# Graph layer with a routed feed-forward layer: expert weights loaded in three turns, split half a turn apart, and two orders of work changed

### What is the reference?

```python
def reference(x, src, dst, ...):
    x = x + gnn(layernorm(x), ...)          # 6250 nodes, D = 256, 100000 edges sorted by dst
    return x + ffn(layernorm(x)[None], ...)[0]

# gnn
t1 = feat @ W1
msg = t1[src] + feat[src] * feat[dst] @ W2
msg = msg / (sqrt(out_deg[src]) * sqrt(out_deg[dst]))[:, None]
agg = segment_sum(msg, dst)
embed = where(in_cnt > 0, t1 + agg, 0) + b
embed = leaky_relu(embed, 0.01)
embed = embed / max(norm(embed), 1e-12)

# ffn, HID = 1024, 8 experts
H = gelu(xf @ W1 + b1)
probs = softmax(H @ Wg + bg)
assign = argmax(probs)
out = sum over e of where(assign == e, probs[e] * (H @ Wd[e] + bd[e]), 0)
```

### What does the change do?

The weights are loaded in turns 0 to 2 (6, 6 and 4 pieces) in place of 0 to 3 (4 each), and the common scale is set after turn 3 in place of 4, so that the splits lie in turns 4 to 11, with the last copy back at the start of turn 12, in place of 5 to 12. Within a turn the splits are staggered: a piece whose high part ScalarE wrote at the end of a turn gets its low part on VectorE in the next turn, ahead of the second segment's edges; the other piece of the turn is split by VectorE after the norms and ahead of the fourth segment's edges. Before, one split stood ahead of the third segment's edges and one at the end of the turn. In turns before 12 the scatter of token rows stands behind the fourth segment's gathers and not ahead of them. In the closing turns ScalarE copies the transposed tokens ahead of the norms, TensorE transposes them ahead of the expert, and in the last of these VectorE splits the tokens ahead of the last selection, with TensorE's order as it was.

```diff
@@ -362,16 +362,16 @@
         STORES = [2 * len(range(q, NT // GC, 3)) for q in range(3)]
         GQ = 4
 
-        WD_LOAD = {0: (0, 1, 2, 3), 1: (6, 7, 8, 9), 2: (4, 5, 10, 11), 3: (12, 13, 14, 15)}
-        WD_ORDER = [q for i in sorted(WD_LOAD) for q in WD_LOAD[i]]
+        WD_LOAD = {0: (0, 1, 2, 3, 6, 7), 1: (8, 9, 10, 11, 12, 13), 2: (4, 5, 14, 15)}
+        WD_ORDER = [(q, i) for i in sorted(WD_LOAD) for q in WD_LOAD[i]]
         WD_SUM = max(WD_LOAD) + 1
         WD_PER = 2
 
         def wd_pieces(i):
             k = (i - WD_SUM - 1) * WD_PER
-            return range(k, min(k + WD_PER, WI)) if k >= 0 else range(0)
-
-        assert WD_SUM + 1 + -(-WI // WD_PER) <= LAG + 1
+            return [q if 0 <= q < WI else None for q in (k - 1, k, k + 1)]
+
+        assert WD_SUM + 1 + -(-WI // WD_PER) <= LAG
 
         def has(t):
             return 0 <= t < NT
@@ -598,10 +598,12 @@
                     scatter_out(j - 2)
                 if i < NI:
                     segment(i, 2)
-                if i < NI and has(i - 5):
+                if LAG <= i < NI:
                     scatter_tok(i - 5)
                 if i < NI:
                     segment(i, 3)
+                if i < LAG and has(i - 5):
+                    scatter_tok(i - 5)
             for j in range(J0 - 2, NJ):
                 scatter_out(j)
             for s in range(OB):
@@ -729,25 +731,26 @@
                     ins.then_inc(gelu2, 1)
 
             for i in range(LATE, NI):
-                t, pieces = i - LATE, list(wd_pieces(i))
+                t, (q0, q1, q2) = i - LATE, wd_pieces(i)
                 j = slot_at(i)
                 if j is not None and j > 0:
                     token_gelu(j - 1)
                 if has(t - 1):
                     tile_xt(t - 1)
                 tile_head(t + 1)
-                for q in pieces[0:1]:
-                    weights_high(q)
+                if q0 is not None:
+                    weights_back(q0)
+                if q1 is not None:
+                    weights_high(q1)
                 if has(t - 1):
                     tile_gelu(t - 1)
                 tile_norms(t)
                 if has(t - 2):
                     tile_exp(t - 2)
-                for q in pieces[0:1]:
-                    weights_back(q)
-                for q in pieces[1:2]:
-                    weights_high(q)
-                    weights_back(q)
+                if q1 is not None:
+                    weights_back(q1)
+                if q2 is not None:
+                    weights_high(q2)
                 if j is not None:
                     token_copy(j)
 
@@ -760,9 +763,9 @@
                     tile_head(t + 1)
                 if has(t - 1):
                     tile_gelu(t - 1)
+                token_copy(j)
                 if has(t):
                     tile_norms(t)
-                token_copy(j)
                 if has(t - 2):
                     tile_exp(t - 2)
 
@@ -1055,6 +1058,8 @@
                     half = slice(b * (KH * P // 2), (b + 1) * (KH * P // 2))
                     hi, lo = out_t[:, 0, half], out_t[:, 1, half]
                     dve.wait_ge(gelu2, 2 * j + b + 1)
+                    if j == 0:
+                        dve.wait_ge(wd_split, WI)
                     if b == 0 and j > 0:
                         dve.wait_ge(y_done, j - 1 if late(j) else j)
                     dve.tensor_scalar(hi, src_t[:, half], scale[:, 3:4], None, ALU.mult).then_inc(h_hi, 1)
@@ -1077,7 +1082,7 @@
                     .then_inc(o_ready, 1)
 
             def body(i):
-                t, j, pieces = i - LATE, slot_at(i), list(wd_pieces(i))
+                t, j, (q0, q1, q2) = i - LATE, slot_at(i), wd_pieces(i)
 
                 def edges(s):
                     n = i * PER + s
@@ -1094,6 +1099,8 @@
                     positions(t - 3)
                 if j is not None:
                     select(j)
+                if q0 is not None:
+                    wd_split_piece(q0)
                 edges(1)
                 if has(t - 2):
                     take_transposed(t - 2)
@@ -1101,27 +1108,26 @@
                     split(j - 1)
                 if has(t):
                     embedding(t, t == 0)
-                for q in pieces[0:1]:
-                    wd_split_piece(q)
                 edges(2)
                 if has(t - 2):
                     take_logits(t - 2)
                     choose(t - 2)
                 if has(t):
                     tile_norm(t)
+                if q1 is not None:
+                    wd_split_piece(q1)
                 edges(3)
                 if j is not None and j > 0:
                     finish(j - 1)
                 if has(t):
                     norm_low(t)
-                for q in pieces[1:2]:
-                    wd_split_piece(q)
 
             def closing(i):
                 t, j = i - LATE, slot_at(i)
                 if has(t - 3):
                     positions(t - 3)
                 if j == J0 - 1:
+                    split(j - 1)
                     select_last()
                 else:
                     select(j)
@@ -1131,7 +1137,8 @@
                     take_transposed(t - 2)
                 if has(t):
                     embedding(t, False)
-                split(j - 1)
+                if j < J0 - 1:
+                    split(j - 1)
                 if has(t - 2):
                     take_logits(t - 2)
                     choose(t - 2)
@@ -1141,8 +1148,8 @@
                 finish(j - 1)
 
             def wd_max_piece(k):
-                q = WD_ORDER[k]
-                dve.wait_ge(wd_in[k // 4], 4 * 16)
+                q, g = WD_ORDER[k]
+                dve.wait_ge(wd_in[g], len(WD_LOAD[g]) * 16)
                 dve.tensor_reduce(wmax[:, q:q + 1], big[:, q * WC * D:(q + 1) * WC * D], AX.X, ALU.max,
                                   apply_absolute_value=True).then_inc(wd_max, 1)
 
@@ -1449,10 +1456,13 @@
                     gates_back(t - 2)
                 if has(t - 1):
                     hidden(t - 1)
+                if j < J0 - 1:
+                    transpose_tok(j)
                 expert(j - 1)
                 if has(t - 2):
                     rank(t - 2)
-                transpose_tok(j)
+                if j == J0 - 1:
+                    transpose_tok(j)
                 hidden2(j)
 
             def sum_w1_maxima():
```

### What does the profiler show before the change?

The page is one execution under the profiler, slowest core; times in us unless marked ns, Lnnn a source line. Parts: engine busy times, 40 slices in busy tenths (PEclk is TensorE's granted clock), DMA queues, the critical chain, the costliest instruction groups (busy, mean ns, idle before and its releaser), DMA issues. The chain is left out here.

```text
span 1437.5 us, 36693 instructions
## 1 busy us (share of the span) xinstructions
PE 1027.6 (71%) x13187; PEld 911.4 (63%) x13187; DVE 887.2 (62%) x2998; ACT 810.6 (56%) x1863; POOL 905.6 (63%) x939
## 2 busy tenths in 40 slices
PE   6941366575748787777868787787877778776896
PEld 6940255464637676666767676676766767665795
DVE  9993555555555665756566565666656566655564
ACT  5882033656565665565655556556565655566463
POOL 6136776767675777777777777777777777501111
PEclk9999976766668898988888898988889898888898
DMA  7228663433343544445444544545454454411420
GB/s 217 61 93 276 194 188 103 115 113 109 114 119 104 144 135 142 145 129 149 132 144 131 146 141 130 150 128 148 131 146 138 137 151 126 129 41 55 113 81 9
DMA packets 101910, 185.32 MB, mean 129 GB/s; under 512 B 20857, under 2 KB 63444, under 8 KB 101732
## 3 DMA queue, kind: packets, MB, share of 16 engines
q0 software_dynamic: 44144, 121.81, 29.0%
q1 hardware_dynamic: 57588, 61.16, 14.5%
HBM read 155.11 MB, written 28.76 MB: 128 GB/s over the span
## 5 line engine op out<-in xcount | busy, mean ns | idle before, releaser
L550 POOL DMA_INDIRECT arena<-g_scratch,src_idx x782 | 752.6, 962 | 246.1 <-issue 228.5
L1286 PE MATMUL bkA<-tile_bufs,arena 128*128 128x64 f16 x3128 | 142.0, 204 | 253.9 <-DMA arena<-g_scratch,src_idx 207.4
L1286 PEld LDWEIGHTS bkA<-tile_bufs,arena 128*128 128x128 f16 x3128 | 124.5, 106 | 280.1 <-DMA arena<-g_scratch,src_idx 185.6
L917 DVE TENSOR_TENSOR accT<-bkA,accT 128x128 f32 x196 | 57.2, 292 | 288.0 <-PE bkA L1289 267.5
L1386 PE MATMUL bkH<-arena 128*128 128x128 f16 x2064 | 192.4, 282 | 57.6 <-ACT arena L716 57.6
L1386 PEld LDWEIGHTS bkH<-arena 128*128 128x128 f16 x2064 | 184.2, 133 | 65.5 <-ACT arena L716 65.5
L672 ACT ACTIVATE arena<-bkH,b_sb,inv 128x128 f32<-128x128 f32 x392 | 142.2, 471 | 136.0 <-PE bkH L1349 128.8
L727 ACT ACTIVATE accT<-bkH,b_sb,inv 128x128 f32<-128x128 f32 x344 | 128.2, 460 | 79.8 <-PE bkH L1386 79.6
L1399 PE MATMUL bkT<-big,arena 128*128 x1176 | 142.9, 279 | 26.5 <-DVE arena L1062 23.6
L1349 PEld LDWEIGHTS bkH<-arena 128*128 128x128 f16 x2352 | 144.9, 102 | 8.6 <-issue 2.5
L1349 PE MATMUL bkH<-arena 128*128 128x128 f16 x2352 | 148.2, 226 | 0.0
(11 more groups left out here) (256 smaller groups left out, 1810.7 us busy)
## 6 DMA issues: line engine op xcount, KB each, us to landing
arena<-g_scratch,src_idx POOLq DMA_INDIRECT x782
accT<-tok_scratch SPq DMA_DIRECT2D x42, 257.0 KB
big<-wd SPq DMA_DIRECT2D x16, 512.0 KB, 9.7
big<-x SPq DMA_DIRECT2D x6, 1024.0 KB, 10.1
xin<-x SPq DMA_DIRECT2D x48, 128.0 KB
tile_bufs<-x SPq DMA_DIRECT2D x48, 128.0 KB, 3.9
dstf<-bd SPq DMA_DIRECT2D x42, 128.0 KB
arena<-tok_scratch SPq DMA_DIRECT2D x14, 257.0 KB, 2.6
```

The source lines that it names most:

```text
L550: pool.indirect_dma_start(rows_h[:, s, j * 2 * D:(j + 1) * 2 * D], None, g_dram[:, :], bass.IndirectOffsetOnAxis(index, 0)).then_inc(done, 16)
L1286: mm(segp[s % 2][:, h, :], rows_h[:, s, at:at + P], woh[:, s % 2, j, :], start=j + a == 0, stop=j + a == nj)
```

### What were the times without the change?

| what | value |
|---|---|
| time, median of 3 runs (lowest to highest) | 1478.91 us (1438.9 to 1482.0) |
| profiled execution, its time and its span | 1439.28 us, 1437.5 us |
| PE busy | 1027.6 us (71%) |
| DVE busy | 887.2 us (62%) |
| ACT busy | 810.6 us (56%) |
| POOL (GpSimd) busy | 905.6 us (63%) |
| L550, gathers on POOL | 782, 962 ns each, 228.5 us of issue between them |
| L580, token scatters on POOL | 49, 1040 ns each, 100.0 us idle before them for the index |

### What was predicted before the run?

It took a VectorE, ScalarE and TensorE chain to bound the weight-splitting turns, and TensorE's token-copy wait to matter in closing turns. 21 + 3 + 9 = 33 us off 1439 gave some 1408; it said 1412, range 1396 to 1450 us.

### Faster or slower?

The edit saved 1.6% of the run time.

The changed kernel takes 1418.44 us (median of 4 executions, 1414.57 to 1453.19), the kernel before in the same comparison 1459.83 us (median of 4, 1438.9 to 1482.0). The ratio is 0.9843, with a 95% interval of 0.98 to 0.9885, so it is faster by 1.6%, some 22 us. The profiled execution took 1414.57 us, with a span of 1412.9 us.

What follows compares the result with a forecast made beforehand.

Steps and rivals of the forecast that it cites:

- a chain of 23.87 us through VectorE, ScalarE and TensorE: Turns that split weights: the chain should fall from 23.87 to 21.0 us, just under GpSimd's 21.3, making the turn GpSimd's.
- 2.6 us off each of eight turns, 21 us: Turns that split weights: with VectorE's 2.91 us wait gone, GpSimd's work sets the turn, saving 21 us.
- 3 us for the stalls at either end: Moved scatter no longer holds back gathers the same turn needs, and earlier scale may shorten the longest stall: 3 us.
- the earlier scale shortens the longest stall: Scatter's index wait on GpSimd: setting the scale earlier may give back part of the longest stall of 7.5 us.
- 9 us for copying tokens ahead of the norms: Closing turns: about 3.5 us in each of two turns with norms, perhaps 1 us in each other.
- The strongest way to the other side: Six weight pieces crowd first gathers, and token copies awaiting their fetch delay ScalarE's norms: gain lost, 1445 us.

### Why was the prediction right in the main turns and wrong at the end and in the size?

**The main cause.** The gain of 1.6% comes mainly from the staggered splits of the expert weights. Turns 5 to 13 took 224.8 us before and 198.7 us after. With the stagger and the old place of the scatter they took 204.3 us, with the stagger and the old loads 203.5 us; with the new place of the scatter alone 225.5 us, and with the new loads alone 221.9 us. Two more kernels with all three parts, which differ only in the closing turns, took 201.7 us each there. So between kernels that are otherwise alike in these turns the stagger takes 17.6 us (221.9 to 204.3, both with the new loads) or 22.0 us (225.5 to 203.5, both with the new place of the scatter), and each of the other two parts 2 to 6 us on top of it, and 3 us or nothing without it. The stagger alone was not run. The reason, as the traces show it, is the order of the chain: before, the second split of a turn stood at its end, where VectorE waited 2.91 us for ScalarE's high part and then worked 1.67 us ahead of the next turn. With the high part written at the end of one turn and the low part in the next, no split waits (before, six waits of 17.5 us in all in 262 to 400 us), and GpSimd, whose scatter had waited 19.2 us for its index in 200 to 400 us, does not wait at all there. The stagger moves both splits of a turn, and the runs do not part the two.

**Right: which chain, and that the turn becomes GpSimd's.** The prediction said that a chain of 23.87 us through VectorE, ScalarE and TensorE sets the turn, that the stagger takes it below GpSimd's own work, and that the turn is then GpSimd's. The turn fell from 23.88 to 21.8 us, and all of GpSimd's idle time there is issue. The Trainium skill, "DMA: Bandwidth & Descriptors", section "SWDGE vs HWDGE vs iDMA", says that a DMA issued from GpSimd has its descriptors written by software on that engine. The trace agrees in so far as each of the 782 gathers holds GpSimd for 964 ns on average, with 0.30 us between two; what GpSimd does in that time no run here shows.

**Mis-sized, and made up elsewhere.** The prediction took 2.6 us off each of eight turns, 21 us, from 16 gathers at 0.95 and 0.30 us and a scatter. Measured, it was 2.1 us in each of six turns, 12.5 us: some gathers take 1.0 to 1.2 us, so GpSimd's turn is 21.8 us and not 21.3. Against that it counted 3 us for the stalls at either end, and these gave 14.0 us: turn 5, in which VectorE of the kernel before sets the scale, fell by 7.3 us and turn 13 by 6.7 us. The reason given, that the earlier scale shortens the longest stall, is not what the runs show: with the new loads alone, which set the scale a turn earlier, the scatter of turn 5 still waited 7.9 us for its index, and the turn took 29.5 us in place of 28.9. With the stagger and the old place of the scatter it took 26.3 us, and with the stagger and the old loads 23.3; the moved scatter alone took it to 23.9 us, but the wait came back in later turns. In turn 13 the first token copy had stood behind the last two splits, and TensorE had waited 11.2 us for it; with the splits ending a turn earlier that order is gone, and with the new loads alone turn 13 fell by 4.2 us. Together 26.1 us where the prediction had 24, a sum that agrees by luck, as two errors cancel.

**Wrong: the closing turns.** The prediction gave 9 us for copying tokens ahead of the norms, because TensorE's hidden layer waits for the copy. The closing part became 4.4 us longer. The step that failed is that this wait of TensorE, the idle time in view, was priced as time of the turn, some 3.5 us in each of two turns. The hidden layer does start earlier (24.9 us behind the last gather in place of 28.2), but the second closing turn, from token scatter to token scatter, took 19.4 us both before and after, and 18.4 us in three other kernels with the old order. Before, TensorE waited 4.43 us for the copy, but of that only a wait of 1.59 us came through to VectorE, which takes TensorE's transposes from behind the hidden layer (0.6 us in the three others). With the copy first that wait is gone, and what sets the turn is ScalarE's exponential of the gate (to 1253.5 us), VectorE's positions, selection and left operands, the embedding on TensorE (1257.6 to 1261.3), GELU and the token copy on ScalarE, and then the norms (from 1266.1), behind which the next exponential stands. On that chain the change loses what it gained: the token copy adds 0.5 us ahead of the norms, about what it took behind them, and TensorE, which has done its hidden layer early, waits 2.74 us for the left operands and then runs the embedding at a granted clock of 0.52 (nearly all at 1.2 GHz), in 3.75 us; before, the embedding came close behind the hidden layer and took 1.99 us at 1.00 (2.4 GHz). All four kernels that copy first have this embedding of 3.6 to 3.8 us in that turn, and all four with the old order 2.0 us. With the whole closing order put back the closing part took 179.3 us, with only the last selection put back 179.9, and with the change 184.8; so copying first gains nothing.

**Missed: the last selection.** In the last closing turn the change splits tokens ahead of the selection of all remaining blocks. The split waits 0.88 us for ScalarE and the selection comes 8.0 us behind the index in place of 4.5; all fetches of the last blocks wait for it. Before, the split lay in the time of the fetch. From the last token scatter to the last scatter of output it took 101.0 us before, 104.2 with the change, and 101.3 with the selection put first again: some 3 us of the 4.4 us lost; the rest lies ahead of that scatter. The prediction did not price this move.

**Missed: the end of the program.** Behind the last scatter of output the kernel before runs on for 10.3 us and the changed one for 4.8. The 5.5 us go with the place of the token scatter in all eight kernels measured: 10.3 us in the three with the old place, 4.7 to 4.8 in the five with the new, that with the scatter alone moved among them. Why, no run here shows. The prediction had no such term, and this gain was luck.

**The size of the whole.** The forecast was 1412 us, counted from the profiled 1439, with a chance of 0.53 for faster by more than 2%. Its own terms add up to 33 us, which leaves 1406 us and not the 1408 it names. Measured were 1418.44 us and 1.6%, with an interval that ends at 2.0%. Between the two profiles turns 5 to 13 gave 26.1 us and the end of the program 5.5; the closing part took 4.4 back, where 9 us were forecast as a gain, and the stretches in which the code is the same or the weights load some 2.5. Given as a gain, the forecast rested on the profiled time alone; the median of before that stood beside it, 1478.91 us, is 40 us higher, and against it 1412 us would be 67 us, three times the measured gain. Such 39 us lie ahead of the first gather in two profiles here, where the change does nothing. The prediction should have asked where those 40 us lay before it named a time. The strongest way to the other side, that six pieces loaded at once crowd the first gathers, did not come: from the first gather to turn 5 it took 102.2 us, against 101.8.

### What carries over to other kernels?

When two engines hand pieces to each other through one buffer, try to let the piece cross the turn's end half done: here the wait at the end of the turn cost the whole loop some 2 us a turn, and with the low part in the next turn it was gone. An engine that stalls in such a loop is not its limit, and moving its stalled instruction gained in these turns only once the chain was shorter than its own work. Before an order is changed to remove a wait, follow the loop from one turn's instruction to the same instruction of the next, count only the part of the wait that comes through to the loop, and look whether an engine's clock is lower behind the new wait. Leave at the front whatever starts a fetch.

### What did the runs show of the hardware?

One GpSimd instruction ahead of the first gather, a scalar operation on 128x49 elements, takes 6 to 9 us or nearly 50 us. VectorE compares, two SBUF inputs each, from 33.7 to 85.5 us with hardly a break. In the changed kernel's profile the GpSimd instruction ended at 44.9 us, and with the scatter alone moved it ended at 85.9 us, 0.4 us behind the last comparison (timelines of GpSimd; the third row is ScalarE's first instruction that waits for it, in that second kernel):

```profile
36.66 8.21 POOL L534 TENSOR_SCALAR nmean<-ssum 128x49 f32<-128x49 f32 x1 [13.09 <-ACTq L627]
```

```profile
36.19 49.67 POOL L534 TENSOR_SCALAR nmean<-ssum 128x49 f32<-128x49 f32 x1 [12.68 <-ACTq L627]
...
85.89 0.52 ACT L620 ACTIVATE emb<-big,nmean 128x256 f32<-128x256 f32 x1 [43.01 <-POOL nmean L534]
```

In the six profiles with the short form it ended within 0.1 us of 44.9 us wherever it had begun (36.0 to 38.8 us); in the other two it took 48.5 and 49.7 us, and the first gather stood at 160.3 us in place of 121.2 to 121.3. The Trainium skill, "SBUF — State Buffer", sections "Who interferes with whom" and "Summary: rules for kernel authors", says that a VectorE instruction with two SBUF inputs contends with a GpSimd instruction that reads SBUF, and that the second to issue is blocked until the first has finished. The traces fit a block rather than a slower pace, as the two long forms began 1.15 us apart and ended within 0.02 us of each other; but it lasted over more than thirty comparisons in a row, of 1.4 us each on average, and not for one. Why it gets through at 44.9 us in one execution and not in another, no run here shows.
